# A gated cross-attention and sparse feed-forward layer: c2 split in 128 rows, tile 2 normalised by VectorE, new instruction orders

### Which function is being tuned?

```python
def xattn(up, down, Wq, Wk, Wv, Wskip):        # up: (16, 64, 512), down: (16, 64, 128)
    q = einsum('oc,bcn->bon', Wq, up)
    k = einsum('oc,bcm->bom', Wk, down)
    v = einsum('oc,bcm->bom', Wv, down)
    attention = softmax(einsum('bcn,bcm->bnm', q, k) / 8, axis=-1)
    return einsum('oc,bcn->bon', Wskip, up) + einsum('bnm,bcm->bcn', attention, v)

def ffn(x, c1, c2, w1, w2t):                    # c1: (16, 512), c2: (1792, 16), w1, w2t: (1792, 512)
    xf = x.reshape(B * T, 512)
    inter = xf @ c1.T @ c2.T
    # in each block of 32 of the 1792 columns only the row of w1 and w2t
    # with the largest value of inter takes part
    idx = argmax(inter.reshape(B * T, 56, 32), -1) + arange(0, 1792, 32)
    h = relu(einsum('bkm,bm->bk', w1[idx], xf))
    return einsum('bk,bkm->bm', h, w2t[idx])

x = x + tanh(g_xattn[0]) * xattn(layernorm(x), ctx, Wq, Wk, Wv, Wskip)
x = x + tanh(g_ffn[0]) * ffn(layernorm(x), c1, c2, w1, w2t)
```

### Which lines change?

c2 (transposed, 16 rows by 1,792) no longer comes from outside in eight copies (896 KB, split in four pieces by column group). It comes once, laid out as 128 rows of 224 values (112 KB). ScalarE makes its high part, GpSimd its low part, one instruction each. SyncE writes both parts to a tensor in the device's memory and reads them back with eight loads into the tile of eight 16-row copies that `inter` uses. SyncE waits for the two parts, and for the writes, between the loads of w1. The first normalisation of tile 2 goes from ScalarE (`mean`, `centre`, `norm1`) to VectorE (`bn_stats` and one `tensor_scalar`), as for tiles 0 and 1. The transposes of tile 0's second normalisation go to another bank. The order of every compute engine is written anew, for the first pair of tiles and in the loop over the later pairs.

```diff
             load_w1(1)
-            sp.dma_start(c2_raw[:, 0:GW], c2T8[:, 0:GW]).then_inc(s_c2[0], 16)
+            sp.dma_start(c2_raw[:], c2T).then_inc(s_c2, 16)
             load_w1(2)
             load_w1(3)
-            sp.dma_start(c2_raw[:, GW:], c2T8[:, GW:]).then_inc(s_c2[1], 16)
             sp.dma_start(ctx_all[:, 2:, :], ctx[:, 2:, :]).then_inc(s_ctx[1], 16)
             sp.dma_start(rows[:, 2:4, :], x_rows[:, 2:4, :]).then_inc(s_x[2], 16)
+            sp.wait_ge(c2_hi_ready, 1)
+            sp.wait_ge(c2_ready, 1)
+            for part in range(2):
+                sp.dma_start(c2_rows[part].rearrange("r (q u) -> (r q) u", q=P // R), c2_part[:, part, :].bitcast(f32)).then_inc(s_c2_out, 16)
             load_w1(4)
+            sp.wait_ge(s_c2_out, 32)
+            for copy in range(P // R):
+                sp.dma_start(c2_rep[copy * R:(copy + 1) * R, :].bitcast(f32), c2_rows[1 if copy < 2 else 0]).then_inc(s_c2_rep, 16)
             load_w1(5)
...
# GpSimd
-            def c2_low(g):
+            def c2_low():
...
+                nc.gpsimd.tensor_tensor(c2_part[:, 1, :], c2_raw[:], c2_part[:, 0, :].bitcast(f32), ALU.subtract).then_inc(c2_ready, 1)
...
# ScalarE, start-up
             ctx_high(1)
+            up_high(0)
             A0_high()
-            tanh_gates()
             w1_high(0)
-            up_high(0)
+            c1_high()
             v0_high()
+            AV_high(1)
             up_high(1)
-            AV_high(1)
-            c1_high()
-            c2_high(0)
-            w1_high(1)
+            c2_high()
             exps(0, 0)
...
# VectorE, start-up
             PT_low(0, 0)
+            PT_low(0, 1)
+            x_stats_step(2)
             inv_sums(1, 1)
-            PT_low(0, 1)
             PT_low(1, 0)
             x2_step(0)
             PT_low(1, 1)
+            x_up(2)
             xf_step(0)
             x2_step(1)
-            xfT_low(0)
+            AV_low(2)
             xf_step(1)
             w1_low(8)
+            xfT_low(0)
             xfT_low(1)
...
# TensorE
             xattn(1)
+            AV(2)
             turn_xf(0)
             keep_busy(4)
             keep_busy(4)
             keep_busy(4)
             turn_xf(1)
+            energy(2)
             low_rank(0)
-            AV(2)
             low_rank(1)
+            HT(0, 0)
             inter(0, 0)
-            HT(0, 0)
-            energy(2)
+            HT(0, 1)
             inter(1, 0)
...
# TensorE, inter
-                if t < 2:
-                    pe.wait_ge(c2_ready, g + 1)
+                if c == 0:
+                    pe.wait_ge(s_c2_rep, 16 * (P // R))
```

More of the change, by code:

```diff
@@ L13, in flamingo_gated_layer @@
     c1T: bass.AP,
-    c2T8: bass.AP,
+    c2T: bass.AP,
     w1T: bass.AP,
@@ L54, in flamingo_gated_layer @@
     FIRSTS = 4
+    EARLY = 3
     EPS = 1e-5
@@ L226, in flamingo_gated_layer @@
         s_c1 = sem("c1_in")
-        s_c2 = [sem("c2_first_in"), sem("c2_rest_in")]
+        s_c2 = sem("c2_in")
+        s_c2_out = sem("c2_rows_written")
+        s_c2_rep = sem("c2_rep_in")
         s_g = sem("gates_in")
@@ L524, in _ @@
             normalise(1, 0)
-            c2_low(0)
+            w1_high(2)
+            w1_low(0)
             normalise(1, 1)
             c1_low()
-            mean1(2)
             ctx_low(2)
+            x_rstd_step(2)
+            rstd2_step(0)
+            up_low(2)
+            rstd2_step(1)
+            w1_low(1)
+            zero_t()
             w1_high(3)
[L531 to L534, removed]
             w1_low(2)
             w1_low(3)
-            up_low(2)
-            c2_low(1)
             w1_low(4)
-            w2_low(1)
+            mean1(3)
+            normalise(2, 0)
             w1_low(5)
+            w2_low(0)
             w1_low(6)
-            normalise(2, 0)
             normalise(2, 1)
             w1_low(7)
-            c2_low(2)
+            rstd1_step(3)
+            w2_low(1)
+            w2_low(2)
+            w2_low(3)
+            w2_low(4)
             hT_low(0, 0)
             hT_low(0, 1)
-            mean1(3)
+            rstd2_step(2)
             ctx_low(3)
[L551 to L556, removed]
             w2_low(5)
@@ L560, in _ @@
             w2_low(7)
+            w2_low(8)
+            mean1(4)
+            hT_low(0, 2)
             hT_low(0, 3)
             normalise(3, 0)
-            c2_low(3)
+            w2_low(9)
             normalise(3, 1)
-            mean1(4)
-            w2_low(8)
+            w2_low(10)
+            w2_low(11)
+            hT_low(0, 4)
+            hT_low(0, 5)
             ctx_low(4)
[L568 to L571, removed]
             rstd2_step(3)
-            w2_low(11)
             rstd1_step(4)
+            up_low(4)
             w2_low(12)
+            hT_low(0, 6)
             w2_low(13)
-            up_low(4)
-            hT_low(0, 6)
             for p in range(1, NP):
@@ L589, in _ @@
                     mean1(b)
+                hT_low(p, 1)
+                if p < NP - 1:
+                    rstd2_step(a)
                     rstd1_step(b)
+                    up_low(b)
                 if a + 2 < TILES:
                     mean1(a + 2)
[L593 to L596, removed]
+                    ctx_low(a + 2)
                     rstd1_step(a + 2)
-                    ctx_low(a + 2)
-                hT_low(p, 2)
-                hT_low(p, 3)
                 if p < NP - 1:
@@ L603, in _ @@
                     normalise(b, 1)
+                hT_low(p, 2)
+                hT_low(p, 3)
                 hT_low(p, 4)
+                if a + 2 < TILES:
+                    up_low(a + 2)
                 if p < NP - 1:
@@ L774, in _ @@
             PT_high(0, 0)
+            PT_high(0, 1)
+            ctx_high(2)
             exps(1, 1)
-            PT_high(0, 1)
             PT_high(1, 0)
+            w1_high(1)
+            tanh_gates()
             w1_high(4)
-            c2_high(1)
-            mean(2)
-            ctx_high(2)
             PT_high(1, 1)
-            centre(2)
             w1_high(5)
-            w2_high(0)
+            w1_high(6)
+            mean(3)
+            up_high(2)
+            AV_high(2)
+            w1_high(7)
@@ L786, in _ @@
+            w1_high(8)
+            w1_high(9)
+            w2_high(0)
+            xfT_high(0)
+            xfT_high(1)
+            t_high(0)
+            exps(2, 0)
+            t_high(1)
+            w1_high(10)
+            exps(2, 1)
+            PT_high(2, 0)
+            ctx_high(3)
             w2_high(1)
             w2_high(2)
[L788 to L799, removed]
+            centre(3)
+            w2_high(3)
+            w2_high(4)
+            PT_high(2, 1)
             relu(0, 0)
[L801 to L804, removed]
+            norm1(3)
             relu(0, 1)
[L806 to L809, removed]
+            w2_high(5)
@@ L810, in _ @@
+            w2_high(6)
+            mean(4)
+            w2_high(7)
             relu(0, 2)
+            w1_high(11)
             hT_high(0, 0)
-            c2_high(3)
+            relu(0, 3)
             hT_high(0, 1)
-            w1_high(11)
-            w2_high(5)
-            mean(3)
             w1_high(12)
-            w2_high(6)
-            centre(3)
-            relu(0, 3)
             w1_high(13)
+            up_high(3)
+            xfT_high(2)
+            w2_high(8)
+            w2_high(9)
@@ L822, in _ @@
+            relu(0, 4)
             AV_high(3)
-            norm1(3)
+            relu(0, 5)
             hT_high(0, 2)
[L825 to L829, removed]
             hT_high(0, 3)
             exps(3, 0)
+            t_high(2)
+            w2_high(10)
+            w2_high(11)
             exps(3, 1)
-            relu(0, 4)
-            relu(0, 5)
             PT_high(3, 0)
-            t_high(2)
-            w2_high(8)
+            PT_high(3, 1)
@@ L838, in _ @@
+            w2_high(12)
+            w2_high(13)
+            ctx_high(4)
             hT_high(0, 4)
-            PT_high(3, 1)
-            w2_high(9)
-            w2_high(10)
+            centre(4)
             hT_high(0, 5)
-            w2_high(11)
-            w2_high(12)
-            centre(4)
             relu(0, 6)
+            norm1(4)
+            up_high(4)
             xfT_high(3)
+            hT_high(0, 6)
             AV_high(4)
-            norm1(4)
-            w2_high(13)
-            up_high(4)
@@ L872, in _ @@
                     norm1(b)
+                    AV_high(b)
+                relu(p, 2)
                 if a + 2 < TILES:
                     mean(a + 2)
+                relu(p, 3)
                 if p < NP - 1:
@@ L908, in _ @@
                     xfT_high(b)
+                relu(p, 6)
+                hT_high(p, 5)
+                if p < NP - 1:
                     t_high(b)
+                hT_high(p, 6)
+                if p < NP - 1:
                     relu(p + 1, 0)
@@ L1102, in _ @@
             PT_low(1, 1)
+            x_up(2)
             xf_step(0)
```

(162 more changed lines are left out.)

148 lines of the change are left out of this document (60 added, 88 removed).

### What did one profiled run look like?

How to read it: one execution, slowest core, us unless ns; L and a number is a source line. 1 busy time by engine, 2 the same in 40 slices (tenths; PEclk the granted TensorE clock), 3 DMA queues, 4 the chain that set the end, 5 groups by cost and what they waited for, 6 DMA issues and landing times.

```text
span 232.8 us, 4025 instructions
## 1 busy us (share of the span) xinstructions
PE 224.0 (96%) x1452; PEld 196.3 (84%) x1452; DVE 168.4 (72%) x298; ACT 117.7 (51%) x336; POOL 116.6 (50%) x137
## 2 busy tenths in 40 slices
PE   7698999999999999999999999999999999999995
PEld 2566599999877899989988899988998899999994
DVE  3757899999599686989548576989658465972612
ACT  3799849966685644664742416644631312131130
POOL 6698789899899641754331601742341402230240
PEclk9999999999999999999999999999999999999999
DMA  6999932210200013111011023111011013121002
GB/s 189 396 408 410 402 122 45 25 23 0 48 1 11 14 23 113 25 24 23 0 25 23 0 25 113 24 25 24 0 23 25 0 23 115 23 46 25 11 11 90
DMA packets 20931, 17.19 MB, mean 74 GB/s; under 512 B 16176, under 2 KB 16816, under 8 KB 20912
## 3 DMA queue, kind: packets, MB, share of 16 engines
q1 hardware_dynamic: 20480, 16.69, 23.0%
q10 hardware_dynamic: 432, 0.26, 0.5%
HBM read 11.17 MB, written 2.10 MB: 57 GB/s over the span
## 4 chain that ended last, share of the span: by engine, by line
PE 84%; DVE 5%; ACT 5%; DMA 3%; issue 2%; POOL 1%; SPq 1%; DVEq 0%
PE HT L340 11%; PE ffn L340 11%; PE HT L341 11%; PE HT L342 11%; PE ffn L342 10%; PE ffn L341 10%; PE in L1331 3%; PE att L340 3%; DMA w_raw<-in_w1T 3%; ACT probs L679 3%; PE att L342 2%; PE att L341 2%; PE att L1278 2%; PE att L1295 2%; PE in L1315 1%
## 5 line engine op out<-in xcount | busy, mean ns | idle before, releaser
L500 POOL TENSOR_TENSOR hT_lo<-h,hT_hi 128x512 fp32r<-128x512 f32 x28 | 36.1, 1293 | 52.5 <-ACT hT_hi L711 52.5
L340 PE MATMUL HT<-xfT,w1T_hi 128*128 128x256 f32 x208 | 58.8, 283 | 0.0
L341 PE MATMUL HT<-xfT,w1T_hi 128*128 128x256 f32 x208 | 58.1, 279 | 0.0
L342 PE MATMUL HT<-xfT,w1T_lo 128*128 128x256 f32 x208 | 58.1, 279 | 0.0
L340 PE MATMUL ffn<-w_hi,hT_hi 128*128 128x512 f32 (+1 forms) x112 | 43.1, 384 | 0.0
L342 PE MATMUL ffn<-w_hi,hT_lo 128*128 128x512 f32 (+1 forms) x112 | 42.4, 379 | 0.0
L341 PE MATMUL ffn<-w_lo,hT_hi 128*128 128x512 f32 (+1 forms) x112 | 42.3, 378 | 0.0
L340 PEld LDWEIGHTS HT<-xfT,w1T_hi 128*128 128x128 f32 x208 | 39.0, 188 | 0.7 <-DVE h L1046 0.3
L341 PEld LDWEIGHTS HT<-xfT,w1T_hi 128*128 128x128 f32 x208 | 39.0, 188 | 0.5
L342 PEld LDWEIGHTS HT<-xfT,w1T_lo 128*128 128x128 f32 x208 | 39.0, 188 | 0.0
L1031 DVE TENSOR_TENSOR_SCAN first<-doubling,in 128x512 bf16<-128x512 bf16 (+1 forms) x32 | 34.7, 1086 | 1.0
(11 more groups left out here) (188 smaller groups left out, 438.4 us busy)
## 6 DMA issues: line engine op xcount, KB each, us to landing
w_raw<-in_w1T SPq DMA_DIRECT2D x7, 512.0 KB, 8.1
w_raw<-in_w SPq DMA_DIRECT2D x7, 512.0 KB, 15.2
out<-rows SPq DMA_DIRECT2D x7, 256.0 KB, 2.3
rows<-in_x SPq DMA_DIRECT2D x1, 1024.0 KB, 18.4
c_raw<-in_c2T SPq DMA_DIRECT2D x1, 640.0 KB, 9.0
rows<-in_x SPq DMA_DIRECT2D x2, 256.0 KB, 3.9
rows<-in_x SPq DMA_DIRECT2D x1, 512.0 KB, 10.0
firstT<-first SPq DMA_TRANSPOSE x32, 2.4
```

The source lines that it names most:

```text
L340: nc.tensor.matmul(ps, lhs_hi, rhs_hi, start=start, stop=False)
L341: nc.tensor.matmul(ps, lhs_hi, rhs_lo, start=False, stop=False)
L342: return nc.tensor.matmul(ps, lhs_lo, rhs_hi, start=False, stop=stop)
L500: nc.gpsimd.tensor_tensor(hT_lo[:, m % 2, :], h[:, m % 2, :], hT_hi[:, m % 2, :].bitcast(f32), ALU.subtract).then_inc(hT_lo_ready, 1)
```

### What were the times without the change?

| what | us |
|---|---|
| median of 3 runs | 235.6 |
| lowest and highest run | 234.82, 237.66 |
| the profiled execution, its own time | 234.61 |
| its span in the profile | 232.8 |

### What happened to the run time?

Change in run time: -0.54%.

| kernel | median us | lowest, highest | runs | profiled execution, its span |
|---|---|---|---|---|
| before | 235.38 | 233.75, 237.66 | 13 | 234.61, 232.8 |
| after | 233.78 | 233.37, 234.81 | 13 | 233.46, 231.6 |

The ratio of after to before is 0.9946, 95% interval 0.9926 to 0.9965: the change is 0.5% faster, and clear of noise.

A forecast was written before the change was run, and what follows sets the result against it. TensorE was taken to bound the kernel from about 30 us on, so only the start-up could move the end. Shifts there nearly cancel; 1.4 us from energy(2) and 0.5 us from stalls give about 2 us off 235.6: 233.6 us, range 230.8 to 237.0.

The forecast's parts named there:

- The exponentials of tile 0 begin 1.2 us sooner: Start-up, ScalarE: smaller c2, one w1 conversion later and first activations converted earlier start them about 1.2 us before 12.26 us.
- AV_low(2) ahead of tile 1's second normalisation gives 1.1 us back: Start-up, VectorE: six operations of about 0.28 us replace a 0.56 us wait before xf_step(1), making it about 1.1 us later.
- energy(2) fits in the wait for tile 1's transposes and saves 1.4 us: Start-up, TensorE: energy(2), formerly 32.92 to 34.35 us, moves into that wait, saving 1.4 us of saturated time.
- A further 0.5 us from stalls: TensorE: the low-rank product's stall and work no longer squeezed in later may bring 0.5 us more.
- The loop over later pairs is saturated in either order and gives nothing: Loop over later pairs: TensorE is full in old and new order, so the reordering should give nothing.
- The change takes no product away, so the products cost what they did: TensorE from about 30 us on: no product removed, so fewer conversions and less c2 arithmetic buy nothing there.
- The copy of c2 through memory stays hidden, as inter is needed late: Loads, at 405 GB/s up to 30 us: the copy should cost nothing, the first inter being needed only after HT(0, 0).
- The strongest way to the other side, a late w2 load that lengthens the start-up by 7 us to about 241 us: Start-up: SyncE's c2 waits and eight issues delay w1 and w2, ScalarE stands; slower by over 2% had chance 0.07.

### Why the prediction of 233.6 us came so near, and where it was wrong

The kernel went from 235.38 to 233.78 us, ratio 0.9946. The forecast of 233.6 us in 230.8 to 237.0 held it. One of its causes was right; that the number came so near was luck, as two effects of 2 to 3 us that it didn't have, of opposite sign, cancelled.

**The main cause of the gain.** Two things make TensorE end sooner. The twelve products of energy(2), 1.4 us, run in the start-up, in a wait that is there anyway. And the new orders leave fewer gaps between products: 1.9 us instead of 4.1 from the first HT product on, counting gaps over 25 ns. Both were shown by undoing them. With energy(2) put back behind the first HT step and filler products in its place the kernel took 2.3 us more, 235.48 against 233.16 us (both with the same 32 unused bytes): 1.4 are the products, and in the profiles the gaps grew by 0.9. With only the loops over the later pairs put back it took 235.76 us, 2.0 us more, of which 1.3 are the loops' by the two profiles. The smaller gaps of the first pair, 1.0 us less between 60 and 80 us, are read from the traces alone; they weren't undone by themselves.

**What held the gain down.** The change made small statistics tiles three tiles wide instead of two. On 32-byte steps that moved every tile behind them by 32 bytes, xfT and the hT tiles, operands of TensorE, among them. HT products then started every 120.0 ns instead of 117.8, down products every 233.1 instead of 229.8, all through the kernel: 2.5 us. The kernel before with 32 unused bytes and nothing else took 238.19 us, ratio 1.0088. The changed kernel with 224 unused bytes, which put the tiles back on their old places modulo 2,048, took 231.84 us, ratio 0.9863, with the old distances. HT began 0.24 us later, and the first inter product, 0.23 us, now comes behind that start instead of ahead of it. The sum is then 1.4 + 2.2 - 2.5 - 0.24 - 0.23 = 0.6 us, where the two spans (232.8 and 231.6) differ by 1.2. The missing 0.6 us isn't assigned; gaps below 25 ns are not in the sum. The two effects can also be had without counting gaps: from the first HT product to the end of the span it was 202.7 us before, 201.3 after, and 198.8 with the 224 bytes.

**What the profiles compared don't show.** The medians of 13 runs differ by 1.6 us and the spans by 1.2. In the start-up the kernel before lets TensorE wait up to 2 us ahead of energy(0), and in 44 of 73 of its executions the mean granted clock was 0.984 to 0.993 over the span instead of 1.00. A second profile of it shows such an execution: 3.4 us at a granted clock of 0.50, from 10.3 us on, and the first HT product 0.9 us later. The changed kernel waits 0.30 us at this place, and its 13 executions all had 0.999 or 1.00. The profiled execution of the kernel before was one at full clock, so the comparison of the two traces has nothing of this. It is a likely part of the 1.6 us; no run undid the order of the early start-up alone.

Point by point:

- *The exponentials of tile 0 begin 1.2 us sooner.* Right: 10.97 instead of 12.26 us.
- *AV_low(2) ahead of tile 1's second normalisation gives 1.1 us back.* Right up to the start of the normalisation: statistics done 1.16 us sooner, the normalisation begun 0.1 sooner. It then took 0.88 us instead of 0.56, so the tile was done 0.24 us later, and HT with it.
- *energy(2) fits in the wait for tile 1's transposes and saves 1.4 us.* Right. It ran from 27.87 to 29.38 us, and HT started at 30.33 where it had started at 30.09.
- *A further 0.5 us from stalls.* The sign was right and the size was not: 2.2 us of gaps went, counting those over 25 ns.
- *The loop over later pairs is saturated in either order and gives nothing.* This step failed, and it rested on a misread row. TensorE was busy for 50.00 of 50.00 us in the stretch shown, and this was taken for "no gap". A product's span in the trace is 0.28 us and the next may start after 0.12, so 0.16 us of gap hide in it. The number of products in the stretch told: 322 before, 326 after, 318 with the old loops in the changed kernel. And between 60 and 80 us, in the first pair, even the busy time of the kernel before was 19.11 of 20.00 us.
- *The change takes no product away, so the products cost what they did.* True of their number, false of their distance: the 32-byte shift cost 2.5 us, and the prediction had no term for it.
- *The copy of c2 through memory stays hidden, as inter is needed late.* The copy itself was in time. What it holds back is the loads behind it: SyncE stands from 6.26 to 12.74 us for the two parts of c2 and then issues the eight loads for 3.57 us, so that the first w2 load is issued at 19.48 us instead of 8.50. It landed at 27.2 us, and ScalarE stood 1.51 us with tile 0's transposes waiting behind it. In the profile of the changed kernel this was covered, as TensorE had energy(2) to do. In the profile with 224 unused bytes the same load landed at 28.4 us and TensorE waited 1.2 us for it. So it was hidden in one execution and not in another, at 1.2 us.
- *The strongest way to the other side, a late w2 load that lengthens the start-up by 7 us to about 241 us.* It didn't come about in the changed kernel, but it is real. The c2 path alone, with the orders of the kernel before, took 241.55 us: ScalarE waited 5.09 us for w2, TensorE 5.2 us, and then ran at half clock into the first HT products at 36.75 us. The new orders ask for one w2 piece ahead of those transposes instead of three, which is the likely reason that the c2 path is affordable there; no run had this order changed alone. No run shows the c2 path bringing time by itself. What the changed kernel would take with the old c2 path wasn't tried.

How much of HT's distance each tile's place decides is open. The down distance followed the hT tiles (229.5 ns on a multiple of 64 bytes, 232.7 with them moved off by 32 and xfT left). With xfT on a multiple of 128 bytes half of the HT steps had 118.4 to 118.9 ns and half 119.8 to 120.1. HT had 117.8 in every kernel that kept it 64 past a multiple of 128 and of 256, the old place: with the tiles of before, 1,792 bytes further on, and 2,048 bytes further on. Moving the hT tiles by 32 bytes changed the HT steps too, with xfT left. So which of the places matters for HT, and by what mechanism, isn't shown.

### What carries over to other kernels?

When TensorE is full, look at the start-to-start distance of its products and at how many it gets through in a stretch, not at its busy share: 50.00 of 50.00 us busy held anything from 318 to 334 records in the kernels here. When a change touches the size of any tile, keep the places of the operands behind it, or compare the undisturbed distance of one kind of product in both traces first; a few unused bytes are the cheapest experiment there is. And a transfer that is early enough for its own reader may still delay what stands behind it in its queue, so follow the issuing engine's order, its waits included, to the next load that somebody waits for. Last, profile the kernel before more than once: its one trace had nothing of the half-clock stretch that most of its executions have.

### What did the runs show of the hardware?

Where a float32 operand tile begins, modulo 64 bytes and more, changes the pace of TensorE by 1.4 to 1.9%: 117.8 or 120.0 ns for 256 columns, 229.8 or 233.1 ns for 512, at full granted clock in the stretches compared. The Trainium skill (SBUF — State Buffer, Operand start alignment) states that an operand may start at any multiple of its element size; that is about what is legal. The traces agree: the kernels here ran with their tiles 32 bytes past a multiple of 64, only slower.

The Trainium skill (TensorE: Matmul & The Clock Gate, Back-to-back issue gap) gives an isolated product N / 2.4 + 2.5 ns, which would be an estimate of 109 ns for 256 columns and 216 ns for 512, and a sustained stream with weight loads about 131 ns at 512. The traces differ: 117.8 and 229.8 ns in the undisturbed steps of the kernel before, with a weight load for every product (1452 of each in its profile), so the measurement decides.

TensorE's granted clock fell from 1.00 to 0.50, from the 2.4 to the 1.2 GHz level, around waits. With only the c2 path changed, TensorE waited 5.2 us, the clock was 0.50 from 33.0 to 36.7 us, and the first HT products started every 0.21 us instead of 0.12. In an execution of the kernel before, it waited 1.54 us and had 0.50 from 10.3 to 13.7 us; in another, it waited 1.97 us at the same place and stayed at 1.00. So the same kernel can show either, and 3.4 us at the lower level made the first HT product 0.9 us later.
